# Path-signature levels 2 and 3 by scans along the time axis, in place of triangular matmuls, in an audio-tower kernel

## The edit

The paths are transposed in a new setup step: channels lie on partitions and the 768 steps on the free axis, and seven kinds of rows (the increment and combinations of it with the path) are written to DRAM. For each half of a batch element (384 steps), SyncE loads them back, each row broadcast to the partitions that need it: partition (i, j) for level 2 and (k mod 2, i, j) for level 3, with four groups of k on the free axis. GpSimd forms the products, and VectorE scans along time: one scan for level 2 and four for level 3 a half. They come out in the layout that `main_of` takes as its left side, so the functions `s2_of`, `a3_of`, `pack_of` of TensorE, `hi_of`, `a2_upper_of`, `packT_of` of ScalarE, `inc2_of`, `a2_of`, `packs_of`, `inc3_of`, `lo_of` of VectorE and `run2_of`, `loc3_of` of GpSimd are gone. `main_of` turns through three PSUM buffers in place of two. Attention and router steps move to other places in the body, the last attention group and the second norm into the next body; scatters go into a fourth stage (b-3), with one body more at the end. The ranks' matmuls take bfloat16 operands. The expert phase keeps its order.

```diff
+        sg = nc.dram_tensor("path_rows", [KINDS, B * C, T * P], F32).ap()
...
+            def load_v(n, b, hh):
+
+                ts = slice(hh * U, hh * U + U)
+                after(sp, p1_ready, n)
+                sp.dma_start(vj[:],
+                             row_of(V, b)[:, :, ts].broadcast_to([P // C, C, U])).then_inc(v_in, 16)
+                for kind, dst in ((B1, b1i), (G1, g1i), (A1H, a1i)):
+                    for h in range(2):
+                        sp.dma_start(dst[64 * h:64 * h + 64, :],
+                                     row_of(kind, b)[0, :, ts].unsqueeze(1).broadcast_to([C, C, U])).then_inc(v_in, 16)
+
+            def load_vk(n, b, hh):
+
+                ts = slice(hh * U, hh * U + U)
+                after(sp, p3_ready, 2 * n)
+                for h in range(2):
+                    src = row_of(V6, b).rearrange("b (q h) t -> b h q t", h=2)[:, h, :, ts]
+                    sp.dma_start(vk[64 * h:64 * h + 64, :, :], src.broadcast_to([64, 4, U])).then_inc(vk_in, 16)
...
+            def products2(n):
+
+                pool.wait_ge(v_in, 16 * 7 * (n + 1))
+                after(pool, a2_ready, n)
+                after(pool, c2_ready, n)
+                g.tensor_tensor(p1[:, 0:U], b1i[:], vj[:], ALU.mult)
+                g.tensor_tensor(q1[:, 1:U + 1], g1i[:], vj[:], ALU.mult)
+                g.tensor_tensor(half2[:], a1i[:], vj[:], ALU.mult).then_inc(p1_ready, 1)
+
+            def products3(n):
+
+                pool.wait_ge(c2_ready, n + 1)
+                pool.wait_ge(vk_in, 16 * 2 * (n + 1))
+                after(pool, a3_ready, 4 * n)
+                for g0 in (0, 2):
+                    g.tensor_tensor(p3[:, g0:g0 + 2, 0:U], grid(c2[:], 2), vk[:, g0:g0 + 2, :], ALU.mult)
+                    g.tensor_tensor(q3[:, g0:g0 + 2, 1:U + 1], grid(e2[:], 2), vk[:, g0:g0 + 2, :], ALU.mult)\
+                        .then_inc(p3_ready, 1)
...
+            def a3_upper(n, hh, g):
+
+                act.wait_ge(a3_ready, 4 * n + 2 * g + 2)
+                after(act, main_done, 6 * (n - 1))
+                a_.activation(a3h[:, hh, 2 * g:2 * g + 2, :], a3[:, 2 * g:2 * g + 2, 0:U], ACT.Copy).then_inc(a3_hi, 1)
...
+            def level2(n, hh):
+
+                dve.wait_ge(p1_ready, n + 1)
+                after(dve, pk_hi, n)
+                after(dve, pk_lo, n)
+                if hh:
+                    dve.wait_ge(a2_ready, n)
+                d.tensor_tensor_scan(a2[:], p1[:], q1[:], a2[:, U:U + 1] if hh else 0.0, ALU.add, ALU.add)\
+                    .then_inc(a2_ready, 1)
+                after(dve, p3_ready, 2 * n)
+                dve.wait_ge(a2_ready, n + 1)
+                d.scalar_tensor_tensor(c2[:], a2[:, 0:U], 3.0, half2[:], ALU.mult, ALU.subtract)
+                d.scalar_tensor_tensor(e2[:], a2[:, 0:U], 3.0, half2[:], ALU.mult, ALU.add).then_inc(c2_ready, 1)
+
+            def pk_lower(n, hh):
+
+                dve.wait_ge(pk_hi, n + 1)
+                d.tensor_tensor(pk4[64:128, hh, :], a2[64:128, 0:U], pk4[64:128, hh, :].bitcast(F32), ALU.subtract)\
+                    .then_inc(pk_lo, 1)
+
+            def level3(n, hh, g):
+
+                dve.wait_ge(p3_ready, 2 * n + g + 1)
+                after(dve, a3_hi, 2 * n)
+                after(dve, a3_lo, 2 * n)
+                if hh:
+                    dve.wait_ge(a3_ready, 4 * n)
+                for q in (2 * g, 2 * g + 1):
+                    d.tensor_tensor_scan(a3[:, q, :], p3[:, q, :], q3[:, q, :], a3[:, q, U:U + 1] if hh else 0.0,
+                                         ALU.add, ALU.add).then_inc(a3_ready, 1)
+
+            def a3_lower(n, hh, g):
+
+                dve.wait_ge(a3_hi, 2 * n + g + 1)
+                gs = slice(2 * g, 2 * g + 2)
+                d.tensor_tensor(a3l[:, hh, gs, :], a3[:, gs, 0:U], a3h[:, hh, gs, :].bitcast(F32), ALU.subtract)\
+                    .then_inc(a3_lo, 1)
...
-                    n, blk = h * LH + m, psP[:, h, m * D:(m + 1) * D]
+                    n, blk = h * LH + m, psM[:, (2 * i + h) % 3, m * D:(m + 1) * D]
...
+                    n, hh = 2 * b + 1 + i // 3, 1 - i // 3
+                    prep = tok and not (later and i >= 3)
+                    ahead = tok and not (later and i >= 0)
+                    if prep and i % 3 == 2:
+                        a3_lower(n, hh, 1)
+                    if i >= 2 and tok:
+                        stats1(b, i - 2)
                     if tok:
                         weigh(b, i, 0)
-
-                    if fin and i == 1:
+                    if i == 0:
+                        if prep:
+                            pk_lower(n, hh)
+                        if att:
+                            var1_of(a)
+                        if fin:
+                            attend(f, 3)
+                            var2_of(f)
+                    if prep and i == 3:
+                        pk_lower(n, hh)
+                    if i == 1 and att:
+                        x1_of(a)
+                    if i == 1 and fin:
+                        x2_of(f)
+                    if i == 2 and att:
+                        k_copy(a)
+                    if att and i >= 3:
+                        negmax_of(a, i - 2)
+                        attend(a, i - 3)
+                    if i == 3 and fin:
+                        link = router_logits(f)
+                    if i == 4 and fin:
+                        router_probs(f, link)
                         choose(link, 0)
-                    if att and i == 1:
-                        k_copy(a)
-                    if fin and i == 1:
                         choices(link)
-                    if fin and i == 2:
-                        ranks(f)
-                    if fin and i == 3:
-                        positions(f)
                     if tok:
                         weigh(b, i, 1)
-
-                    if fin and i == 0:
-                        link = router_logits(f)
-                    if att and i >= 1:
-                        if 2 <= i < T - 1:
-                            attend(a, i - 2)
-                        if i - 1 < 4:
-                            negmax_of(a, i - 1)
-                if tok:
-                    lo_of(b + 1, 0)
-                if att:
-                    attend(a, len(GROUPS) - 1)
-                    var2_of(a)
-
-            inc2_of(0)
-            a2_of(0)
-            inc3_of(0, 0, v_nxt)
-            packs_of(0)
-            inc3_of(0, 1, v_nxt)
-            lo_of(0, 0)
+                    if prep and i % 3 == 0:
+                        level3(n, hh, 0)
+                    if prep and i % 3 == 1:
+                        level3(n, hh, 1)
+                        a3_lower(n, hh, 0)
+                    if i == 2 and att:
+                        negmax_of(a, 0)
+                    if ahead and i % 3 == 2:
+                        level2(n + 1, 1 - hh)
+                    if i == 5 and fin:
+                        ranks(f)
+                        positions(f)
...
             def main_of(b, i, h):
-                after(pe, weighed, LH * (2 * T * b + 2 * i + h - 1))
-                if h == 0:
-                    pe.wait_ge(a3_lo, 2 * T * b + 2 * i + 2)
-                    pe.wait_ge(pack_copied, T * b + i + 1)
-                o = psP[:, h, :]
+                n, hh = 2 * b + i // 3, i // 3
+                after(pe, weighed, LH * (2 * T * b + 2 * i + h - 2))
+                if h == 0 and i % 3 == 0:
+                    pe.wait_ge(a3_lo, 2 * n + 2)
+                    pe.wait_ge(pk_lo, n + 1)
+                    if isinstance(b, int) and n == 0:
+                        pe.wait_ge(ones_in, 32)
+                    pe.wait_ge(pk_in[hh], 16 * 3 * (b + 1))
+                o = psM[:, (2 * i + h) % 3, :]
...
             def x1T_of(a):
                 pe.wait_ge(x1_ready, a + 1)
                 pe.wait_ge(x1_upper, a + 1)
+                after(pe, pT_ready, 4 * a)
                 for i in range(T):
-                    if i in (0, 4):
-                        after(pe, x2T_ready, 2 * a - 1 + i // 4)
                     ins = t_.transpose(psW[:, i * P:(i + 1) * P], x1[:, i, :], ident[:])
                 ins.then_inc(x1T_psum, 1)
...
+            def x2T_of(f, h):
+                if h == 0:
+                    pe.wait_ge(x2_ready, f + 1)
+                    pe.wait_ge(x2_upper, f + 1)
+                    after(pe, rank_read, f)
+                else:
+                    pe.wait_ge(x2T_ready, 2 * f + 1)
+                for i in range(3):
+                    ins = t_.transpose(psR[:, i * P:(i + 1) * P], x2[:, 3 * h + i, :], ident[:])
+                ins.then_inc(x2T_psum, 1)
...
+                t_.matmul(o, before16[:], mask[:].rearrange("p t e -> p (t e)"), start=True, stop=False)
...
             def body(b, tok, att, fin):
                 a, f = b - 1, b - 2
-                if att:
-                    path_of(a, T - 1)
                 for i in range(T):
                     if tok:
```

(169 more changed lines are left out.)

539 lines of the change are left out of this document (219 added, 320 removed).

## The program it belongs to

```python
def step(levels, v):                      # v: the increment of the path, 8 channels
    e = [v]
    for k in range(1, d):
        e.append(_outer(e[-1], v) / (k + 1))
    for k in range(d):                    # levels of 8, 64, 512 and 4096 channels
        acc = levels[k] + e[k]
        for i in range(k):
            acc = acc + _outer(levels[i], e[k - 1 - i])
        new.append(acc)
    sig = jnp.concatenate(new, axis=-1)
...
h = sigs @ W.T + b                        # (16, 749, 128)
h = h + attn(layernorm(h))                # K = x W^T, scores x K^T, causal softmax, x + P K
h = h + moe(layernorm(h))                 # 16 experts, top 2, 128 -> 512 -> 128, exact gelu
```

## The kernel as it stood

| what | value |
|---|---|
| median of three runs | 1875.58 us (1875.47 to 1878.34) |
| profiled execution | 1879.51 us, span 1877.8 us |
| TensorE matmul busy | 1640.3 us (87%) |
| VectorE busy | 1202.1 us (64%) |
| ScalarE busy | 660.1 us (35%) |
| GpSimd busy | 767.1 us (41%) |
| first main product (L1181) starts | 33.03 us |
| granted TensorE clock, mean of the span | 0.931 |

### Its profile

One profiled execution on the slowest core, in us unless ns is written; L12 is line 12 of the kernel. 1 busy time (PEld: TensorE's weight loads), 2 busy tenths in 40 slices (PEclk: granted clock), 3 DMA queues, 4 the chain that ended last, 5 costly groups with the idle time before them and its releaser, 6 DMA issues. The chain is left out here.

```text
span 1877.8 us, 37460 instructions
## 1 busy us (share of the span) xinstructions
PE 1640.3 (87%) x10130; PEld 1443.1 (77%) x10131; DVE 1202.1 (64%) x4325; ACT 660.1 (35%) x1819; POOL 767.1 (41%) x701
## 2 busy tenths in 40 slices
PE   4999998989899898999989899897459889888882
PEld 3887877878787787877878787786349888877882
DVE  6667767667667667767667667765446556555551
ACT  2233222232322323323322322322136556555551
POOL 3202414133231422324132231422348777777774
PEclk9999989999898998989989899997579999999996
DMA  4000000000000000000000000000444444444442
GB/s 151 33 1 9 26 1 26 6 20 13 13 26 0 26 12 15 18 9 26 5 22 12 15 26 1 26 10 16 139 98 67 61 65 67 63 57 59 67 63 28
DMA packets 76939, 65.52 MB, mean 35 GB/s; under 512 B 11601, under 2 KB 68514, under 8 KB 76706
## 3 DMA queue, kind: packets, MB, share of 16 engines
q0 software_dynamic: 37664, 27.29, 10.3%
q1 hardware_dynamic: 38018, 36.18, 6.6%
q10 hardware_dynamic: 1152, 1.08, 0.2%
HBM read 28.69 MB, written 35.83 MB: 34 GB/s over the span
## 5 line engine op out<-in xcount | busy, mean ns | idle before, releaser
L493 POOL DMA_INDIRECT out<-yr,destu x218 | 352.8, 1618 | 143.2 <-DMA out<-yr,destu 60.2
L1181 PE MATMUL psP<-w4h,a3l 128*128 128x512 f32 x768 | 327.0, 426 | 0.0
L1181 PE MATMUL psP<-w4l,a3h 128*128 128x512 f32 x768 | 306.7, 399 | 0.0
L1181 PE MATMUL psP<-w4h,a3h 128*128 128x512 f32 x768 | 306.5, 399 | 0.0
L789 DVE SCALAR_TENSOR_TENSOR dyp<-psP,v_cur,dyp 128x128 f32<-128x128 f32 x576 | 164.3, 343 | 123.3 <-PE psP L1186 123.2
L439 POOL DMA_INDIRECT sorted_x<-xrow,posu x192 | 188.7, 983 | 61.7 <-issue 61.7
L562 ACT ACTIVATE probs<-psW,negmax 128x128 f32<-128x128 f32 (+2 forms) x96 | 60.4, 634 | 414.9 <-DVE negmax L855 414.9
L767 DVE SCALAR_TENSOR_TENSOR a3l<-psA,carry,a3h 128x128 fp32r<-128x128 f32 x388 | 116.3, 345 | 120.3 <-ACT a3h L516 118.8
L1181 PEld LDWEIGHTS psP<-w4h,a3h 128*128 128x128 f32 x768 | 146.2, 190 | 35.9
L1181 PEld LDWEIGHTS psP<-w4h,a3l 128*128 128x128 f32 x768 | 148.4, 193 | 29.7
L1181 PEld LDWEIGHTS psP<-w4l,a3h 128*128 128x128 f32 x768 | 148.1, 193 | 29.5
(11 more groups left out here) (248 smaller groups left out, 3788.6 us busy)
## 6 DMA issues: line engine op xcount, KB each, us to landing
xg<-sorted_x SPq DMA_DIRECT2D x112, 132.0 KB, 2.2
w_all<-w SPq DMA_DIRECT2D x2, 4096.0 KB, 14.8
out<-h SPq DMA_DIRECT2D x16, 320.0 KB
out<-yr,destu POOLq DMA_INDIRECT x218, 3.4
sorted_x<-xrow,posu POOLq DMA_INDIRECT x192, 2.3
w_all<-w SPq DMA_DIRECT2D x4, 512.0 KB, 5.3
sorted_x<-fill SPq DMA_DIRECT2D x9, 132.0 KB, 3.7
sorted_x<-fill ACTq DMA_DIRECT2D x8, 132.0 KB, 3.1
```

What stands on the lines that cost most here:

```text
L493: g.indirect_dma_start(out=out, out_offset=bass.IndirectOffsetOnAxis(ap=destu[:, k, s:s + 1], axis=0), in_=yr[:, k, s * D:(s + 1) * D], in ...
L1181: t_.matmul(o, left, right[:, k, cols], start=first, stop=False)
```

## A guess before measuring

The prediction took TensorE as the loop's bound (busy 375.5 of 400 us): 16 bodies times 15 us saved, 30 us given back, 1876 - 240 + 30 = 1666 us; it predicted 1662 us, between 1595 and 1740 us.

## On the chip

The kernel now needs 11.0% more time.

The kernel with the change takes 2082.86 us (median of four runs, 2079.68 to 2086.78), the kernel before 1875.78 us in the same comparison: ratio 1.1103, 95% interval 1.1084 to 1.1122. It is slower by 11%, where 1662 us was forecast.

The account below looks back on a forecast made before the run.

Parts of the forecast that it names:

- Less work for TensorE: Loop body: TensorE loses transposes and level-3 products, 8.9 us a body, and about 1.5 us of level-2 products and lighter ranks.
- The old stop closes, and new ones stay small: Once a body TensorE stands still for 4.5 us; transposes issued later should mostly close this gap.
- small new waits: Loop body: new waits expected to come, so 15 us a body was taken of up to 18 us.
- Three PSUM buffers take up bursts: Loop body: VectorE's work is no bound but uneven, and three PSUM buffers absorb that unevenness; no size given.
- The clock: After TensorE's 4.5 us standstill, 5 us at clock 0.50 once a body; it should mostly go, worth some 3 us.
- VectorE's work: Loop body: VectorE loses 19 us and gains 13 to 16 us, so needs 50 to 53 us of 65.
- GpSimd "fits": Loop body: GpSimd gets perhaps 18 us of products on top of its scatters and has room for them.
- Set-up and drain: Outside the loop: DRAM round trip delays the first product from 33 to 50 or 60 us, one more stage; 30 us.
- The strongest way to a slower kernel: Loop: scans slowed by GpSimd's products take 3.5 us each, VectorE needs 82 us a body, 1938 us; slower 0.03.

## Review

### Why the prediction was wrong

The forecast was 1662 us (its sum gives 1666), from a body of 80 us that would shrink by 15 us; the kernel took 2082.86 us against 1875.78 us, and a body grew from 77.8 to 88.5 us.

**The main cause.** The change moved the maximum of the scores and an attention step, on VectorE, ahead of the weighting of a tile's second group, while TensorE issues those scores behind that group. So VectorE waited for TensorE (228.0 us in the loop) and then TensorE for VectorE's sum `dy` (306.3 us), in turns. With these two calls alone put back behind the weighting the kernel took 1899.4 us, 11.0 us a body less. A second part of the same kind is the pile at the border of two bodies (level 2, ranks, positions, two variances and an attention step between two weightings), where TensorE stood for 15 us: with ranks and positions put ahead of the last weighting, and the last attention step and second variance behind the first tile's, the kernel took 2008.3 us, 4.9 us a body less. With both it took 1822.2 us, 0.9725 of the kernel before (0.9709 to 0.9741), with every instruction of the change in place. The two faults of order cost 261 us; the rest of the change, scans, set-up and all, is a gain of 53 us. The DMA traffic that the change adds is no cause of the loss: the loop of that faster kernel moved 59 GB/s, where the change moved 48 and the kernel before 18.

**Less work for TensorE: right.** The prediction took 8.9 us a body for the transposes and level-3 products and 1.5 us for level 2 and ranks, from 1.48 us a tile in the timeline. In the loop TensorE was busy for 1177.5 us before, at a clock of 0.95, and for 997.9 us in the kernel with the altered order, at 0.93: 11.2 us a body less. The change as it stands hides this, for the products run longer at a clock of 0.84.

**The old stop closes, and new ones stay small: the step that failed.** The 4.5 us stop once a body was to close mostly, since the norms' transposes are issued later. The wait for ScalarE's copy did go, but the first norm's transposes then waited for VectorE: 60.3 us in the loop before, 44.2 us after, and 87.1 us in the altered order. And "small new waits", for which 3 of 18 us were set aside, became 21.9 us a body of standing still in all, against 4.2 us before. The diff showed both orders side by side: VectorE's next step in tiles 3 to 5 needed scores that stood behind `main_of(b, i, 1)` in TensorE's list. I compared busy times and did not follow one tile through both lists.

**Three PSUM buffers take up bursts: not where it mattered.** They let main groups run ahead, and main products did not wait in the loop. TensorE stopped at the product of the path sum, which stands one group further in its list and needs `dy` itself. A buffer more gave no slack to a product that needs the late result. The number of buffers was not varied by itself.

**The clock: right in kind, with the wrong sign.** The prediction took some 3 us a body for the slow stretch behind the old stop, where a stop of 4.5 us was followed by 5 us at 0.50. The same came about at the longer stops: 0.50 in the last 11 us of the 15 us stop and in the 3.6 us of TensorE's work behind it. Over the loop the clock went from 0.95 to 0.84; with the late maximum alone it was 0.90, and TensorE's busy time fell from 1064.9 to 994.7 us with the same products. A stop can so be paid for more than once, but by no fixed factor: with the late maximum alone TensorE stood still for 106 us less and was busy for 70 us less, with the border alone 69 and 10 us, with both 187 and 67 us. The Trainium skill (TensorE: Matmul & The Clock Gate, Part 1) describes a clock that is at 1.2 GHz when the engine has been idle; these rows agree with it.

**VectorE's work: mis-sized.** The prediction gave it 50 to 53 us a body, down from 56. It was busy for 983.2 us in the loop, 61.4 us a body, up from 54.5. A scan of 385 elements takes 0.94 to 1.02 us, ten a body, where 0.6 to 0.9 us were estimated:

```profile
L834 DVE TENSOR_TENSOR_SCAN a<-p,q 128x385 f32<-128x385 f32 x32 | 28.8, 943 | 0.0
L834 DVE TENSOR_TENSOR_SCAN a<-p,a,q 128x385 f32<-128x385 f32 x28 | 27.0, 1008 | 0.2
```

The Trainium skill (DVE: opcode table, instruction layouts, handler registers and perf-mode slots, section 6, Datapath and trigger behaviour) says that the built-in scan runs at half throughput; the trace agrees roughly, for a plain operation of 384 elements takes 0.55 us. Another 6.0 of the 61.4 us are GpSimd's hold on VectorE: with the level-3 products cut to 8 of 384 steps (level 3 left out for the rest) VectorE was busy for 887.0 us, 55.4 us a body, with the same instructions. Yet amount was not what cost the time. With level-3 scans and subtractions cut to 8 steps VectorE lost 8.9 us of work a body and the kernel gained 2.8 us; and the altered order, with all the work, ran faster than the kernel before.

**GpSimd "fits": not as meant.** Its products are 20.9 us a body (eight of 1.86 us and six of 1.0 us) and it is busy for 40% of the loop, but they run into VectorE's steps. Cutting the level-3 ones gave 6.2 us a body in the order of the change and 1.6 us in the altered order, where ranks and positions no longer meet them (257 ns for a step that took 1668 ns). So about three quarters of that cost came through the order, too.

**Set-up and drain: right, a little short.** 30 us were given; 36.3 us were measured, 26.4 us ahead of the first main product and 9.9 us behind the last.

The strongest way to a slower kernel that the prediction named, VectorE full at 82 us a body for scans of 3.5 us, did not come about: a level-3 scan took 1.0 us on average and 2.6 us at most, and VectorE was busy for 69% of the loop. The kernel became slower with no engine full.

What stays open: with the altered order TensorE still stands 5.4 us a body for the first norm (87.1 us in 15 stops). That GpSimd's power step and its level-2 products cause it, which run beside the norm while that takes 4.5 us for 1.1 us of work, was read from the timeline and not tried. Nor is it known why VectorE stands for a shorter time at the start of a loop round (2.1 us in place of 4.4 us) when the border is altered; that is up to 28 of the 261 us.

### What to carry to other kernels

Where each engine follows a fixed list, take one unit of work through the lists of both engines and ask for each wait whether its producer stands ahead of or behind the consumer's own last result; two lists that cross cost a stop on both sides, and no busy share shows it. Results that another engine needs next are made first, and statistics, positions and the like go into time in which the engine would wait anyway. When a new way to compute comes with a new order, measure the new order with the old work or the new work with the old order: here two places in one engine's list cost 261 us, and all the rest brought 53 us.

### What the runs showed of the hardware that I had not expected

A VectorE operation on 96 elements with two inputs in SBUF (L1007) takes 257 ns by itself and 1.5 to 1.9 us beside GpSimd's 1.8 us products; one on 2 elements takes 1.74 us. Each waits out the product that is running: at the border of two bodies four short steps in a row (L1007 twice, L1010, L1011) ended 0.02 to 0.12 us after the four products beside them. The reductions between them (252 to 255 ns) and the weightings that read PSUM (332 to 352 ns for all 576) are not touched. The Trainium skill (SBUF — State Buffer, Who interferes with whom) says just this: a VectorE instruction with two SBUF inputs contends with a GpSimd instruction that reads SBUF, as does one in a 2-port mode, over a shared port pair that is locked for a whole instruction, and one with a single SBUF input outside these modes does not. The runs agree. GpSimd's indirect DMAs did not hold up the norm's copy-like operations: four took 1.14 us at 861.60 us, beside such DMAs.

The first operation of a loop round on VectorE comes 4.4 us after the last of the round before, with nothing that the profile shows to wait for (53.4 us in 12 rounds of the kernel with the change). It lies in the border pile, where it counts. It is no fixed cost: it was 3.0 us in the kernel before (39.6 us in 13 rounds) and 2.1 us in the kernel with the altered order (25.7 us in 12 rounds). Why it differs no run shows.
